# x turned on TensorE for the first norm, its inverse roots spread by products with four rows, and later taps loaded behind the first maps

### What is the reference?

```python
def _ln_c(v, eps=1e-06):                      # v is (8, 128, 16, 16)
    m = jnp.mean(v, axis=1, keepdims=True)    # over the 128 channels
    s = jnp.var(v, axis=1, keepdims=True)
    return (v - m) / jnp.sqrt(s + eps)

# first mixer
qkv = _conv(x, w_qkv)                                     # 1 x 1, 128 -> 384 channels
agg = _conv(_conv(qkv, w_dw, groups=C3), w_pw, groups=3 * DIM)   # 5 x 5, then groups of 8
qkv = jnp.concatenate([qkv, agg], axis=1)
...                                                       # relu linear attention, 16 heads, projection
x = x + _L0_conv_ref(_ln_c(x), ...)
t = t + _L0_ffn_ref(_ln_t(t), ...)                        # 8 experts, top 2
x = x + _L1_conv_ref(_ln_c(x), ...)                       # softmax attention
t = t + _L1_ffn_ref(_ln_t(t), ...)                        # 16 experts, top 2
```

### What does the change do?

x is no longer loaded with tokens on the partitions: TensorE turns the 16 tiles of `xs` into banks 0 to 3, and the statistics read those. The inverse roots of a chunk, a 128 x 4 tile, are turned to four rows on four partitions (`inv_row`); four products with K = 4, whose left sides (`row_of`) hold one row of ones each, spread them. The diagonals on ScalarE are gone. The last two of five tap loads are issued behind the maps of units 1 and 3. The steps of unit 0 each wait for their own map. All four q head products (`head(2, c)`) stand at steps 2 to 5, where two stood before step 0. One product of 512 columns whose result is not used (`keep_clock(7, 1)`) stands first on TensorE. VectorE's relu of q moves from step 4 to step 8.

```diff
--- before.py
+++ after.py
@@ -367,26 +371,17 @@
 
         @block.sync
         def _(sp):
-            def x_load(c):
-
+            for c in range(NCH):
                 sp.dma_start(chunk(xs, c), chunk(x, c)).then_inc(x_in[c], 16)
 
-            def xt_load(c):
-
-                sp.dma_start(chunk(xc, c), chunk(x_tok, c)).then_inc(xt_in[c], 16)
-
-            xt_load(0)
-            xt_load(1)
-            x_load(0)
-            xt_load(2)
-            x_load(1)
-            xt_load(3)
-            x_load(2)
-            x_load(3)
-            for i, (a, b) in enumerate(TAP_PARTS):
+            def taps_load(i):
+
+                a, b = TAP_PARTS[i]
                 sp.dma_start(taps[:, a:b, :], taps_in[:, a:b, :]).then_inc(taps_landed[i], 16)
-                if i == 2:
-                    sp.dma_start(wT[:, W_P0:W_SM + 1, :], late_w).then_inc(w_in, 16)
+
+            for i in range(3):
+                taps_load(i)
+            sp.dma_start(wT[:, W_P0:W_SM + 1, :], late_w).then_inc(w_in, 16)
 
             def rows_store(r):
 
@@ -402,7 +397,11 @@
                     for g in range(v * GU, (v + 1) * GU):
                         sp.dma_start(cmap[:, t, g, :],
                                      heads_raw[t][G8 * g:G8 * (g + 1), :, :, :].rearrange("p x y b -> p x (y b)"))\
-                            .then_inc(map_in[n], 16)
+                            .then_inc(map_in[n] if n else map_first[g], 16)
+                if n == 1:
+                    taps_load(3)
+                if n == 3:
+                    taps_load(4)
                 if n >= MAPS_AHEAD:
                     u = n - MAPS_AHEAD
                     if u < LAST:
@@ -452,6 +451,10 @@
             pool.affine_select(out=center[:, :], in_=center[:, :], compare_op=ALU.not_equal, fill=1.0 - 1.0 / C,
                                base=0, pattern=[[-1, 128]], channel_multiplier=1).then_inc(norm_consts, 1)
 
+            pool.memset(row_of[:, :, :], 0.0).then_inc(rows_of, 1)
+            pool.wait_ge(rows_of, 1)
+            pool.affine_select(out=row_of[:, :, :], in_=row_of[:, :, :], compare_op=ALU.not_equal, fill=1.0,
+                               base=0, pattern=[[-1, 4], [0, 128]], channel_multiplier=1).then_inc(rows_of, 1)
             pool.memset(blk16[:, :], 1.0).then_inc(att_consts, 1)
             pool.wait_ge(att_consts, 1)
             v = blk16[:, :].rearrange("p (g i) -> p g i", i=HD)
@@ -560,12 +563,10 @@
                     tiles = slice(4 * c, 4 * c + 4)
                     act.wait_ge(x_aggr, 4 * c + 4)
                     act.activation(ln_r[:, 0, tiles], x_mv[:, tiles, 1], ACT.Sqrt, bias=eps[:, 0:1]).then_inc(x_root, 1)
-                    act.wait_ge(x_inv, c + 1)
                     if c >= 2:
                         act.wait_ge(x_spread, c - 1)
-                    for i in range(4):
-                        act.activation(ln_diag[:, c % 2, i, :], ident[:, :], ACT.Copy,
-                                       scale=ln_r[:, 1, 4 * c + i:4 * c + i + 1]).then_inc(x_diag, 1)
+                    act.wait_ge(x_inv_turned, c + 1)
+                    act.activation(inv_row[:, c % 2, :], bank[7][0:4, 0:128], ACT.Copy).then_inc(x_inv_row, 1)
                 if c >= 2:
                     head_copy(0, c - 2)
             for n in (1, 2):
@@ -780,9 +781,9 @@
 
             def x_stats_of(c):
 
-                dve.wait_ge(xt_in[c], 16)
+                dve.wait_ge(x_turned, c + 1)
                 for i in range(4 * c, 4 * c + 4):
-                    dve.bn_stats(x_stat[:, i, :], xc[:, i * 128:(i + 1) * 128]).then_inc(x_stats, 1)
+                    dve.bn_stats(x_stat[:, i, :], bank[c][:, (i % 4) * 128:(i % 4 + 1) * 128]).then_inc(x_stats, 1)
                 for i in range(4 * c, 4 * c + 4):
                     dve.wait_ge(x_stats, i + 1)
                     dve.bn_aggr(x_mv[:, i, :], x_stat[:, i, :]).then_inc(x_aggr, 1)
@@ -791,13 +792,13 @@
 
                 dve.wait_ge(x_root, c + 1)
                 dve.reciprocal(ln_r[:, 1, 4 * c:4 * c + 4], ln_r[:, 0, 4 * c:4 * c + 4]).then_inc(x_inv, 1)
-
             def x_scale(c):
 
                 dve.wait_ge(x_in[c], 16)
                 dve.wait_ge(x_spread, c + 1)
                 dve.tensor_tensor(chunk(xn, c), chunk(xs, c), bank[4 + c % 3][:, :], ALU.mult).then_inc(x_norm, 1)
 
+            dve.wait_ge(norm_consts, 9)
             x_stats_of(0)
             for c in range(NCH):
                 if c + 1 < NCH:
@@ -840,7 +841,7 @@
                     build_weights(dve, u, i)
             dve.wait_ge(att_consts, 3)
             for s in range(GU * len(UNITS)):
-                if s == 4:
+                if s == 8:
                     dve.wait_ge(head_a, 3 * NCH)
                     dve.tensor_scalar(q_rows[:, :, :, :].rearrange("p b x y -> p b (x y)"),
                                       heads_raw[0][:, :, :, :].rearrange("p x y b -> p b (x y)"), 0.0, None, ALU.max)\
@@ -1149,24 +1150,49 @@
 
             def spread_scale(c):
 
-                pe.wait_ge(x_diag, 4 * c + 4)
+                pe.wait_ge(x_inv_row, c + 1)
                 if c >= 3:
                     pe.wait_ge(x_norm, c - 2)
-                pe.matmul(bank[4 + c % 3][:, :], ones[:, :], ln_diag[:, c % 2, :, :].rearrange("p j q -> p (j q)"),
-                          start=True, stop=True).then_inc(x_spread, 1)
-
+                for j in range(4):
+                    mm = pe.matmul(bank[4 + c % 3][:, j * 128:(j + 1) * 128], row_of[:, j, :], inv_row[:, c % 2, :],
+                                   start=True, stop=True)
+                mm.then_inc(x_spread, 1)
+
+            def turn_inverse(c):
+
+                pe.wait_ge(x_inv, c + 1)
+                if c == 0:
+                    pe.wait_ge(wq_ready, 1)
+                else:
+                    pe.wait_ge(x_inv_row, c)
+                pe.transpose(bank[7][0:4, 0:128], ln_r[:, 1, 4 * c:4 * c + 4], ident[:, :]).then_inc(x_inv_turned, 1)
+
+            def turn_x(c):
+
+                pe.wait_ge(x_in[c], 16)
+                for i in range(4 * c, 4 * c + 4):
+                    mm = pe.transpose(bank[c][:, (i % 4) * 128:(i % 4 + 1) * 128], xs[:, i * 128:(i + 1) * 128],
+                                      ident[:, :])
+                mm.then_inc(x_turned, 1)
+
+            keep_clock(7, 1)
+            turn_x(0)
             pe.wait_ge(qkv_in, 16)
             pe.matmul(bank[7][:, 0:3 * 128], center[:, :], wq_raw[:, :, :].rearrange("p j q -> p (j q)"),
                       start=True, stop=True).then_inc(wq_mm, 1)
-            for c in range(NCH):
+            turn_x(1)
+            turn_x(2)
+            turn_inverse(0)
+            turn_x(3)
+            pe.wait_ge(rows_of, 2)
+            spread_scale(0)
+            for c in range(1, NCH):
+                turn_inverse(c)
                 spread_scale(c)
-                if c >= 1:
-                    head(0, c - 1)
+                head(0, c - 1)
             head(0, NCH - 1)
             for c in range(NCH):
                 head(1, c)
-            head(2, 0)
-            head(2, 1)
 
             def turn_kv(h, b):
                 i = h * B + b
@@ -1219,8 +1245,8 @@
 
             stages = (turn_kv, kv_product, num_den, turn_rows)
             for s in range(GU * len(UNITS)):
-                if s in (2, 3):
-                    head(2, s)
+                if 2 <= s < 2 + NCH:
+                    head(2, s - 2)
                 if s == 10:
                     pe.wait_ge(w_in, 16)
                     pe.wait_ge(head_a, 3 * NCH)
@@ -1239,7 +1265,9 @@
                             stage(h, n - lag)
                 u, i = s // GU, s % GU
                 t, v = UNITS[u]
-                if i == 0:
+                if u == 0:
+                    pe.wait_ge(map_first[i], 16)
+                elif i == 0:
                     pe.wait_ge(map_in[u], 16 * GU)
                     if u >= 2:
                         pe.wait_ge(conv_copied, u - 1)
```

More of the change, by code:

```diff
@@ L103, with metaformer @@
 TAP_PARTS = [(GT, GT + GU), (GT + GU, GT + 2 * GU), (GT + 2 * GU, 2 * GT), (2 * GT, 3 * GT), (0, GT)]
-def metaformer(nc, x, x_tok, qkv_w, taps_in, late_w, w1, w2, b2, up1, down1, out):
+def metaformer(nc, x, qkv_w, taps_in, late_w, w1, w2, b2, up1, down1, out):
     tok_dram = [nc.dram_tensor(f"tok{r}", (T, C), F32, kind="Internal").ap() for r in range(2)]
@@ L143, in metaformer @@
         wq_raw = sb("wq_raw", [128, 3, 128])
+        row_of = sb("row_of", [4, 4, 128])
+        inv_row = sb("inv_row", [4, 2, 128])
         SM = {n: i for i, n in enumerate(
@@ L237, in metaformer @@
         x_in = [sem(f"x_in{c}") for c in range(NCH)]
-        xt_in = [sem(f"xt_in{c}") for c in range(NCH)]
         qkv_in, w_in = sem("qkv_in"), sem("w_in")
         taps_landed = [sem(f"taps_in{i}") for i in range(len(TAP_PARTS))]
-        x_stats, x_aggr, x_root, x_inv, x_diag = (sem("x_stats"), sem("x_aggr"), sem("x_root"),
-                                                  sem("x_inv"), sem("x_diag"))
```

(12 more changed lines are left out.)

### Where does the old version spend its time?

The page is one execution under the profiler, slowest core; times in us unless marked ns, Lnnn a source line. Parts: engine busy times, 40 slices in busy tenths (PEclk is TensorE's granted clock), DMA queues, the critical chain, the costliest instruction groups (busy, mean ns, idle before and its releaser), DMA issues.

```text
span 405.9 us, 7931 instructions
## 1 busy us (share of the span) xinstructions
PE 340.5 (84%) x2404; PEld 292.3 (72%) x2404; DVE 220.7 (54%) x565; ACT 212.4 (52%) x554; POOL 179.0 (44%) x202
## 2 busy tenths in 40 slices
PE   2989999998796579999999489989726999999804
PEld 0359999998574369999999246766523999999802
DVE  3535556651286726676777185476784344445415
ACT  4663233333275637777664084376553577766413
POOL 4735952530003277667775300000306777776720
PEclk9989999999999559999999978999966699999965
DMA  7634544432491338831111440000031222111155
GB/s 234 250 57 87 100 92 106 75 37 38 59 390 59 110 86 330 303 102 54 53 47 41 124 111 0 0 2 0 0 105 37 54 55 53 55 48 51 52 148 186
DMA packets 34184, 38.47 MB, mean 95 GB/s; under 512 B 3680, under 2 KB 28640, under 8 KB 33376
## 3 DMA queue, kind: packets, MB, share of 16 engines
q1 hardware_dynamic: 22620, 25.79, 21.8%
q0 software_dynamic: 4096, 8.40, 7.0%
q10 hardware_dynamic: 7428, 3.77, 4.4%
HBM read 24.31 MB, written 7.34 MB: 78 GB/s over the span
## 4 chain that ended last, share of the span: by engine, by line
PE 73%; DMA 8%; DVE 8%; ACT 4%; issue 3%; ACTq 1%; POOL 1%; SPq 1%; POOLq 0%; DVEq 0%
PE bank L1342 21%; PE bank L1252 13%; PE bank L1359 13%; DMA ln_sq<-y 3%; PE bank L1351 2%; PE bank L1424 2%; PE bank L1269 2%; PE bank L1189 2%; PE bank L1383 2%; PE bank L1204 2%; PE bank L1177 1%; DMA x_rows<-tok,token 1%; PE bank L1147 1%; PE bank L1133 1%; PE bank L1155 1%
## 5 line engine op out<-in xcount | busy, mean ns | idle before, releaser
L1342 PE MATMUL bank<-x_cols,w_block 128*128 x688 | 99.2, 291 | 3.6 <-ACT x_cols L687 3.5
L1342 PEld LDWEIGHTS bank<-x_cols,w_block 128*128 128x128 f32 x688 | 90.2, 205 | 6.3 <-issue 5.8
L510 POOL DMA_INDIRECT x_rows<-tok,token x64 | 60.7, 949 | 49.3 <-DVE dest L970 27.1
L517 POOL DMA_INDIRECT y<-wide,dest x64 | 62.3, 973 | 24.6 <-issue 13.6
L1359 PE MATMUL bank<-w_down,h_cols 128*128 x500 | 69.8, 276 | 1.0 <-DVE wide L1046 1.0
L1359 PEld LDWEIGHTS bank<-w_down,h_cols 128*128 128x128 f32 x500 | 62.5, 192 | 1.6 <-issue 1.4
L1252 PE MATMUL bank<-cmap,cw 128*128 128x112 f32 (+2 forms) x480 | 59.0, 279 | 1.9 <-DMA cmap<-heads 1.9
L1252 PEld LDWEIGHTS bank<-cmap,cw 128*128 128x128 f32 x480 | 57.3, 197 | 3.7 <-DMA cmap<-heads 2.7
L684 ACT ACTIVATE w_block<-w_up 128x512 f32 x86 | 53.4, 621 | 0.9 <-issue 0.7
L321 POOL TENSOR_TENSOR cw<-taps 128x640 f32<-128x640 f32 x24 | 36.4, 1541 | 37.3 <-PE bank L1252 30.3
L504 POOL MEMSET wide<- 128x4096 f32 x2 | 7.0, 3512 | 97.3 <-DVE xs L1097 60.6
(11 more groups left out here) (188 smaller groups left out, 533.7 us busy)
## 6 DMA issues: line engine op xcount, KB each, us to landing
w_up<-in_up_dram SPq DMA_DIRECT2D x4, 1024.0 KB
cmap<-heads SPq DMA_DIRECT2D x48, 64.0 KB
w_up<-in_w_dram SPq DMA_DIRECT2D x1, 2048.0 KB, 7.9
w_down<-in_w_dram SPq DMA_DIRECT2D x1, 2048.0 KB, 13.5
tok<-ln_sq SPq DMA_DIRECT2D x8, 256.0 KB, 2.4
w_down<-in_down_dram SPq DMA_DIRECT2D x4, 512.0 KB
wide<-y SPq DMA_DIRECT2D x8, 256.0 KB, 5.5
ln_sq<-y ACTq DMA_DIRECT2D x8, 256.0 KB, 6.1
```

The costliest lines, as they stand in the source:

```text
L510: pool.indirect_dma_start(out=x_rows[:, j % RING, :], out_offset=None, in_=tok_dram[r], in_offset=bass.IndirectOffsetOnAxis(ap=token[r][:, ...
L517: pool.indirect_dma_start(out=y_dram[r], in_=y_acc[:, s * C:(s + 1) * C], in_offset=None, out_offset=bass.IndirectOffsetOnAxis(ap=dest[r][ ...
L1342: mm = pe.matmul(bank[2 + j % UPS][:, i * 128:(i + 1) * 128], w_block[:, j % 3, i * 128:(i + 1) * 128], x_cols[:, bass.ds(place[j] & ((NB ...
```

### What were the times without the change?

| | |
|---|---|
| time, median of 3 (lowest to highest) | 406.81 us (406.48 to 407.57) |
| the profiled execution's own time | 407.65 us |
| its span in the profile | 405.9 us |
| busy: PE (TensorE products) | 340.5 us, 84% |
| busy: DVE (VectorE), ACT (ScalarE), POOL (GpSimd) | 220.7, 212.4, 179.0 us |
| share of PE in the chain that ended last | 73% |
| share of DMA in that chain | 8% |

### Faster or slower?

The kernel now needs 2.7% more time.

The changed kernel took 418.84 us, median of 10 runs (415.61 to 422.58), against 407.19 us (405.21 to 408.92) for the kernel before on the same chips. The ratio is 1.027, with a 95% interval of 1.0224 to 1.0316: slower by about 11 us, where 405.0 us was forecast. The profiled execution took 418.04 us, with a span of 416.3 us against 405.9 us. One run each of the changed kernel (422.58 us), of the one with the stores sooner (420.23 us) and of the one with both causes undone (411.93 us) fell in a slower state of the chip, and the ratios, unlike the medians, leave them out.

What follows compares the result with a forecast made beforehand. The prediction took a serial chain (norm, first head products, copies, map stores, then convolution on TensorE) to bound the first 35 us. Its terms, -1.3 - 1.55 + 1.74 - 0.7 = -1.8 us, gave 405.0 us, range 402.7 to 406.8.

Steps and rivals of the forecast that it cites:

- The spread keeps its 512 columns, so its 1.13 us should stay: Norm: spreading the inverse roots by four-row products was to take about 1.13 us, as the old spread did.
- The later taps are needed only by the fifth unit and cost nothing: Tap loads: the delayed taps were said to be needed about 20 us later, by the fifth unit, at no cost.
- An earlier start of the convolution should survive to the end nearly whole: Convolution: TensorE was taken as the chain from 27.2 us on, so nearly all of an earlier start should remain.
- The norm 1.3 us sooner: Norm, first 35 us: the last head copy of the first maps, which ended at 21.30 us, was put 1.3 us earlier.
- the round through TensorE: Norm: about 2.4 us on TensorE was to replace ScalarE's round of diagonals, root and head copy, about 2.65 us.
- Waiting for the first map only, 1.55 us: Convolution start: the first product waits for the first map, issued about 1.55 us sooner than the fourth, gaining that.
- Two head products back, 1.74 us: Convolution start: two head products of 0.87 us each come back behind the first product, adding 1.74 us.
- The clock in the first products, 0.7 us: First 20 products: 4.11 us, some 1.9 us more than at full clock; only 0.7 us counted as gain.
- An idle stretch of 2 us: Before the convolution's first products: about 2 us of idle time was to remain, so only 0.7 us was counted for the clock.
- The other side: Strongest case for slower: TensorE's turns in program order delay the first maps by 3 us, giving 408.2 us; chance of slower 0.10.

Runs made afterwards that it cites:

- the one with the stores sooner: Changed kernel with MAPS_AHEAD 3 instead of 4: a unit's odd stores stand behind map loads three units ahead, not four; 416.8 us, ratio 1.0108 to 1.0241.

### Why was the prediction wrong?

**Main cause.** The changed kernel lost about 11 us to two things. First, the spread of the inverse roots by products with four rows let the granted clock of TensorE fall from 1.00 to 0.50, where it stayed from 14 to 27 us, which delayed the first maps from 21.32 to 26.68 us; with the same products over 128 rows, zeros in the added ones, the clock held at 1.00, the first maps were issued at 20.74 us, and the kernel took 412.96 instead of 418.84 us. Second, the two tap loads of 704 KB amid the map loads delayed the stores of the first convolved unit, for which ScalarE and then TensorE waited: TensorE idled 4.62 us near 50 us, the clock fell meanwhile, and its next 3.1 us of work ran at half speed. With only these two loads put back in front the kernel took 415.12 us. With the old norm and the rest of the change it took 412.28 us, against 406.7 us for the kernel before. With 128 rows and the loads in front it took 407.44 us, and the 0.7 us to the kernel before are within the measurement.

The two overlap. In medians:

| | later taps amid the maps | later taps in front |
|---|---|---|
| spread with 4 rows | 418.84 us | 415.12 us |
| spread with 128 rows | 412.96 us | 407.44 us |

The rows are worth 5.9 us with late taps and 7.7 us with early ones, the loads 3.7 and 5.5 us. The intervals of these kernels, 0.9 to 1.9 us to either side, do not settle a difference of 1.8 us. The ends of the convolution in the four profiles have the same one (115.26 and 111.54 us with four rows, 111.40 and 105.84 us with 128). With late taps and 128 rows the maps came sooner but not the stores by as much, so TensorE idled 5.96 instead of 4.62 us and then worked 4.7 instead of 3.1 us at half clock.

**"The spread keeps its 512 columns, so its 1.13 us should stay": failed.** At the full clock it held, 1.15 us. But two of the four spreads ran at half clock and took 2.07 us, and the head product between them 2.00 us, against 0.86 us at the full clock with 128 rows. A price taken from a row holds only at that row's clock, and the change altered the work on which the clock hangs. The Trainium skill, "TensorE: Matmul & The Clock Gate", section "Part 1: The HAM clock gate", says that the clock follows how busy the array has been; here busy time alone did not tell, as 3.64 us busy in 4 lost the clock with four rows and 3.23 us kept it with 128. Its section "Part 4: PE-mode transpose" says that transposes do not count as busy in the same way. The kernel with 128 rows had the same turns of x as the changed one and kept its clock, so the turns did not suffice to lose it; whether they took part was not measured.

**"The later taps are needed only by the fifth unit and cost nothing": failed.** It asked who needs the taps, not what stands behind them. Two issues of 0.80 and 0.91 us and two transfers of 704 KB came ahead of the first unit's stores. With only these two loads put back in front, TensorE idled 1.11 us in place of 4.62 us.

**"An earlier start of the convolution should survive to the end nearly whole": failed, and would have failed without the two losses.** TensorE was the chain from 27.2 us in the profile before, but the sync queue ran beside it with hardly any slack. In the kernel with both losses undone the stores issued at 38.22 us had landed at 44.1 us; an estimate from this puts those of the kernel before, issued at 38.40 us, at about 44.3 us, and its copy began at 44.48 us. So hardly 0.2 us were free before. The sum for that kernel closes: 2.80 us of earlier start and 1.63 us from the clock, less 1.74 us for two head products moved behind the start and 2.26 us of TensorE idle at the stores, leave 0.4 us, and its convolution ended 0.38 us sooner (105.84 against 106.22 us).

**The norm 1.3 us sooner: mis-sized.** With the clock held, the last head copy of the first maps ended 0.2 to 0.6 us sooner (21.08 us with both losses undone and 20.72 us with only the rows restored, against 21.30 us). With both undone the round through TensorE, forecast at 2.4 us, took 2.55 us (spreads at 11.72, 14.27 and 16.81 us), and the first head product came no sooner, at 12.88 us against 12.87 us before.

**Waiting for the first map only, 1.55 us: right in kind, too small.** With both losses undone it took 3.3 us in place of 5.9 us from first issue to first product, a gain of 2.6 us. The prediction's own rows allow most of that: the first map was issued at 21.32 us and the fourth at 23.68 us, 2.36 us apart and not 1.55 us. **Two head products back, 1.74 us:** right, they stand in the chain at 0.87 us each. **The clock in the first products, 0.7 us: too small.** The ten products for two maps, 20 records, took 2.48 us in place of 4.11 us, a gain of 1.6 us. An idle stretch of 2 us was expected before them; it measured 1.04 us, against 1.91 us before, and the clock held. The three together gave 2.5 us in the kernel with both losses undone, more than the 0.5 us forecast, and nearly all of it was spent at the stores.

**The other side.** The strongest case for slower had the first maps late by 3 us through the round trips, and the time at 408.2 us. Its own terms give more: 3 us in place of the 1.3 us gained by the norm, with the other terms as they were, make 409.3 us. The maps were late by 5.4 us, through the clock, and the case had no wait for the stores.

### What carries over to other kernels?

A cheaper product is not cheaper when it lets the clock fall: before thinning the rows of products in a stretch that is otherwise light, look at the granted clock there, and after the change look again; padding with zero rows cost nothing in the length of a spread (1.16 against 1.15 us) and bought back 6 us. Before moving a load to "later", list what is issued behind it on that queue and when each of these is waited for: the harm is done to them, not to the one who needs the load. And when TensorE is the chain, ask of every other engine and queue how much slack it has beside it, for a head start is worth only the smallest of these. And a wait of TensorE can cost more than its length: in the changed kernel 4.62 us of it cost 6.2 us, as the clock was at half behind it.

### What did the runs show of the hardware?

- TensorE's granted clock fell from 2.4 to 1.2 GHz while its records were busy 3.64 us of 4 us with a mix of four-row products, turns and head products, and did not fall there with 128 rows. All four profiles with four rows showed the fall (at 10.8, 12.1, 13.4 and 13.8 us), and none of the four with 128 rows, or with the old diagonals, which also use 128, showed it before the first maps were issued.
- In the changed kernel it stayed at half for some 13 us, with TensorE busy for most of it (4.54 of 5 us from 15 to 20 us, all of 20 to 26 us), and returned during head products of 128 rows and 512 columns.
- In the five profiles in which TensorE idled for 2.53 to 5.96 us behind the stores, the clock fell again, and 3.1 to 6.3 us of work ran at half speed; in the two in which it idled for 1.11 and 2.26 us the clock stayed at 1.00.
- Issuing set the pace: 20 loads of 64 KB took 16.60 to 17.08 us of the sync queue, 0.83 to 0.85 us each. The Trainium skill, "DMA: Bandwidth & Descriptors", section "Issuing engines are not separate DMA queues", calls the time to initiate a transfer usually small beside the transfer. Here the first load landed in about 3.3 us, and one issue was a quarter of that, but 20 of them on one queue set the time of everything behind them.
- A store of 64 KB right behind a load of 704 KB landed after 7.25 us, one with only maps ahead of it after 4.91 us.
